# Splitting the LSTM step of an eight-core kernel by state half: a gate bank, sum, tanh and cell chain for each 128 rows

**Profiler page.** One profiled execution on the slowest core, in us unless ns is written; L12 is line 12 of the kernel. 1 busy time (PEld: TensorE's weight loads), 2 busy tenths in 40 slices (PEclk: granted clock), 3 DMA queues, 4 the chain that ended last, 5 costly groups with the idle time before them and its releaser, 6 DMA issues.

```text
span 1262.7 us, 52611 instructions; the slowest of 8 cores (1248.4 to 1262.7 us)
## 1 busy us (share of the span) xinstructions
PE 1065.4 (84%) x21756; PEld 895.9 (71%) x21756; DVE 839.0 (66%) x5958; ACT 494.3 (39%) x2165; POOL 11.1 (1%) x26
## 2 busy tenths in 40 slices
PE   6687777887877788878999999898899998886876
PEld 2376667776644455558999999886799997775774
DVE  1577776667777777777666666676766667676445
ACT  2334334223445545544444443222345442222541
POOL 1000000000000000000000000000000000000000
PEclk9555555555555555555555555555555555555787
DMA  9300000000399979956132332101024432110650
GB/s 268 127 3 3 3 2 3 3 2 19 90 274 259 258 217 284 276 177 252 69 136 74 132 135 103 55 17 69 16 94 192 147 137 103 69 69 3 218 188 3
DMA packets 39708, 143.63 MB, mean 114 GB/s; under 512 B 4440, under 2 KB 5096, under 8 KB 31021
## 3 DMA queue, kind: packets, MB, share of 16 engines
q1 hardware_dynamic: 39197, 139.63, 34.2%
q0 software_dynamic: 272, 0.66, 0.2%
HBM read 114.84 MB, written 25.43 MB: 111 GB/s over the span
## 4 chain that ended last, share of the span: by engine, by line
PE 39%; DVE 28%; issue 11%; ACT 11%; DMA 8%; SPq 1%; DVEq 1%; POOL 0%; POOLq 0%
PE GIFG L1381 12%; DVE WORK L861 9%; PE GIFG L1386 8%; DMA EW<-in_factors 7%; PE DP L1453 7%; PE AP L1453 5%; ACT TG L603 5%; ACT CELL L607 4%; DVE CELL L851 4%; DVE H L866 4%; DVE EW L1321 3%; DVE XP L976 2%; DVE H L869 2%; ACT XP L639 1%; PE GO L1386 1%
## 5 line engine op out<-in xcount | busy, mean ns | idle before, releaser
L1381 PE MATMUL GIFG<-H,WL 128*128 128x1 f16 x6144 | 244.7, 167 | 111.0 <-DVE H L866 103.9
L1381 PEld LDWEIGHTS GIFG<-H,WL 128*128 128x128 f16 x6144 | 203.8, 105 | 143.6 <-DVE H L866 128.9
L603 ACT ACTIVATE TG<-CELL 128x6 f32<-128x6 f32 x512 | 90.7, 177 | 532.1 <-DVE CELL L851 531.6
L1386 PE MATMUL GIFG<-H,WH 128*128 128x2 f16 x6144 | 234.8, 165 | 0.1
L1386 PEld LDWEIGHTS GIFG<-H,WH 128*128 128x128 f16 x6144 | 203.4, 104 | 0.0
L851 DVE TENSOR_REDUCE CELL<-GIFG 128x6 f32<-128x12 f32 x512 | 97.4, 190 | 132.4 <-PE GIFG L1386 130.1
L861 DVE SCALAR_TENSOR_TENSOR WORK<-TG 128x2 f32<-128x2 f32 x1024 | 146.4, 180 | 34.8 <-ACT TG L603 12.1
L866 DVE SCALAR_TENSOR_TENSOR H<-TG,CELL 128x2 f16<-128x2 f32 x512 | 81.3, 159 | 114.3 <-ACT CELL L607 114.3
L861 DVE DVE_READ_ACCUMULATOR WORK<-TG 128x1 f32 x1024 | 136.0, 163 | 0.0
L1395 PEld LDWEIGHTS GIFG<-XP,IDH 128*128 128x128 f16 x512 | 68.3, 133 | 90.9 <-DVE CELL L851 48.7
L1453 PE MATMUL AP<-QH,EW 128*128 128x115 f16 (+2 forms) x960 | 126.5, 258 | 5.0 <-issue 5.0
(11 more groups left out here) (275 smaller groups left out, 1979.7 us busy)
## 6 DMA issues: line engine op xcount, KB each, us to landing
EW<-split_weights SPq DMA_DIRECT2D x66, 1024.0 KB, 7.2
EW<-in_stream SPq DMA_DIRECT2D x48, 512.0 KB, 6.8
split_weights<-EW SPq DMA_DIRECT2D x48, 512.0 KB, 8.4
EW<-in_factors SPq DMA_DIRECT2D x32, 256.0 KB, 7.1
EW<-in_factors SPq DMA_DIRECT2D x8, 512.0 KB, 14.0
EW<-in_resident SPq DMA_DIRECT2D x8, 512.0 KB, 14.1
EW<-in_tmpw SPq DMA_DIRECT2D x6, 256.0 KB, 9.9
EW<-in_resident SPq DMA_DIRECT2D x2, 256.0 KB, 14.5
```

The lines of the kernel that those rows point to most:

```text
L603: A_.activation(TG[:, 0:6], PRE, ACT.Tanh, scale=1.0 / 128).then_inc(l_gate, 1)
L1381: PE.matmul(bank[:, 2 * (pos - at):2 * (pos - at) + 1], wh(WL, c, pos), h[:, 2 * c:2 * c + 1], start=False, stop=False)
L1386: ins = PE.matmul(bank[:, 2 * (pos - at):2 * (pos - at) + 2], wh(WH, c, pos), h[:, 2 * c:2 * c + 2], start=False, stop=last and c == C - 1)
```

**Starting point.**

| what | value |
|---|---|
| time, median of 3 runs | 1266.15 us (1265.96 to 1272.1) |
| span of the profiled execution (slowest of 8 cores) | 1262.7 us (the cores: 1248.4 to 1262.7 us) |
| PE busy | 1065.4 us (84%) |
| DVE busy | 839.0 us (66%) |
| ACT busy | 494.3 us (39%) |
| chain that ended last | PE 39%, DVE 28%, issue 11%, ACT 11%, DMA 8% |
| L603, tanh of i, f, g read from PSUM, x512 | 177 ns each |
| L605, tanh of o read from SBUF, x512 | 202 ns each |
| L607, tanh of the cell value read from PSUM, x512 | 157 ns each |
| L866 (high part of the new state) in 800 to 900 us | 47 |

**Reference program.**

```python
def _L1_cond_ref(x, h0, Wx, Wh, b):
    Hdim = h0.shape[1]
    x_proj = jnp.einsum('ntd,df->ntf', x, Wx) + b

    def step(carry, xp_t):
        prev_h, prev_c = carry
        h_bar = xp_t + prev_h @ Wh
        i = jax.nn.sigmoid(h_bar[:, 0:Hdim])
        f = jax.nn.sigmoid(h_bar[:, Hdim:2 * Hdim])
        o = jax.nn.sigmoid(h_bar[:, 2 * Hdim:3 * Hdim])
        g = jnp.tanh(h_bar[:, 3 * Hdim:4 * Hdim])
        next_c = f * prev_c + i * g
        next_h = o * jnp.tanh(next_c)
        return ((next_h, next_c), next_h)
    ...
    _, hs = jax.lax.scan(step, (h0, c0), xs)
    return jnp.swapaxes(hs, 0, 1)
```

**Change tried.** The gates are ordered so that i, f and g of the first state half lie in a bank of their own (`LGA`), those of the second half in another (`LGB`) and both o gates in a third (`LGO`). For each half there is an own sum, tanh, multiply-add with accumulation, tanh of the cell value, and write of the high part, each with its own semaphore. TensorE's low-weight products for half 0 of the old state wait for that half's high part alone. The sums go into columns 8 and up of the gate banks, and cell value and its tanh (`DC`, `TC`) go from PSUM to SBUF. The bank of each group is filled anew once its tanh has been taken, where before it was once its sum had been taken. The start-up code, which used the old banks as scratch space, uses the new ones.

```diff
@@ -103,7 +103,7 @@
-GATE_AT = [0, 1, 2, 3, 6, 7, 4, 5]
+GATE_AT = [0, 2, 6, 1, 3, 7, 4, 5]
@@ -328,14 +328,15 @@
         H16 = [sb(f"H16{i}", [P, C * 2], F16) for i in range(2)]
         HF0 = sb("HF0", [P, C])
 
-        TG, PREO, WORK = sb("TG", [P, GC + C]), sb("PREO", [P, C]), sb("WORK", [P, 2 * C])
+        TG = sb("TG", [P, 4 * C])
+        TOG, WORK, DC, TC = (sb(n, [P, w]) for n, w in (("TOG", C), ("WORK", 2 * C), ("DC", C), ("TC", C)))
 
         DP = [ctx.enter_context(nc.psum_tensor(f"DP{i}", [P, 512], F32)) for i in range(DB)]
         AP_ = [ctx.enter_context(nc.psum_tensor(f"AP{i}", [P, 512], F32)) for i in range(AB)]
 
-        GIFG, GO, CELL = (ctx.enter_context(nc.psum_tensor(n, [P, 512], F32)) for n in ("GIFG", "GO", "CELL"))
-        PRE, DC, TC = CELL[:, 0:6], CELL[:, 8:8 + C], CELL[:, 16:16 + C]
-        CS = TG[:, 6:8]
+        LGA, LGB, LGO = (ctx.enter_context(nc.psum_tensor(n, [P, 512], F32)) for n in ("LGA", "LGB", "LGO"))
+        GATES3 = ((LGA, 0, 3), (LGB, 3, 3), (LGO, 6, 2))
+        CS = TG[:, :].rearrange("p (c k) -> p c k", c=C)[:, :, 3]
 
         s_cond, s_w1, s_base, s_rows, s_late, x_first, x_in, s_gen = (
             sem(n) for n in ("s_cond", "s_w1", "s_base", "s_rows", "s_late", "x_first", "x_in", "s_gen"))
@@ -357,8 +358,9 @@
             sem(n) for n in ("h_row", "r_row", "hs_ready", "sq", "xn_row", "u_add"))
         p_in, p_out, hb_full, hs_tanh, n_row = (sem(n) for n in ("p_in", "p_out", "hb_full", "hs_tanh", "n_row"))
         out_row, st_out, x2_hi, x2_lo = (sem(n) for n in ("out_row", "st_out", "x2_hi", "x2_lo"))
-        l_ifg, l_o, l_sum, l_sumo, l_gate, l_cell, l_tanh, l_c, l_hi, l_h, l_lo = (
-            sem(n) for n in ("l_ifg", "l_o", "l_sum", "l_sumo", "l_gate", "l_cell", "l_tanh", "l_c", "l_hi", "l_h", "l_lo"))
+        l_pre, l_sum, l_gate = ([sem(f"{n}{x}") for x in "abo"] for n in ("l_pre", "l_sum", "l_gate"))
+        l_cell, l_tanh, l_hi = ([sem(f"{n}{x}") for x in "ab"] for n in ("l_cell", "l_tanh", "l_hi"))
+        l_h, l_lo = sem("l_h"), sem("l_lo")
 
         V, A_, PE, G = nc.vector, nc.scalar, nc.tensor, nc.gpsimd
         block = ctx.enter_context(nc.Block())
@@ -599,12 +601,14 @@
             def step(t):
                 n = t + 1
 
-                act.wait_ge(l_sum, n)
-                A_.activation(TG[:, 0:6], PRE, ACT.Tanh, scale=1.0 / 128).then_inc(l_gate, 1)
-                act.wait_ge(l_sumo, n)
-                A_.activation(TG[:, 8:10], PREO[:, :], ACT.Tanh, scale=1.0 / 128)
-                act.wait_ge(l_cell, n)
-                A_.activation(TC, DC, ACT.Tanh, scale=0.5).then_inc(l_tanh, 1)
+                for c in range(C):
+                    act.wait_ge(l_sum[c], n)
+                    A_.activation(TG[:, 4 * c:4 * c + 3], (LGA, LGB)[c][:, 8:11], ACT.Tanh, scale=1.0 / 128).then_inc(l_gate[c], 1)
+                act.wait_ge(l_sum[2], n)
+                A_.activation(TOG[:, :], LGO[:, 8:10], ACT.Tanh, scale=1.0 / 128).then_inc(l_gate[2], 1)
+                for c in range(C):
+                    act.wait_ge(l_cell[c], n)
+                    A_.activation(TC[:, c:c + 1], DC[:, c:c + 1], ACT.Tanh, scale=0.5).then_inc(l_tanh[c], 1)
 
             def hi(part, stage, dst, cols, scale=1.0, i=0, rows=P):
                 at = d_at(part, stage, i)
@@ -790,7 +794,8 @@
             V.drain()
             h0v = H16[0][:, :].rearrange("p (c v) -> p c v", v=2)
             V.tensor_copy(h0v[:, :, 0], HF0[:, :])
-            done(l_hi)
+            V.drain().then_inc(l_hi[0], 1)
+            V.drain().then_inc(l_hi[1], 1)
             V.tensor_tensor(h0v[:, :, 1], HF0[:, :], h0v[:, :, 0], ALU.subtract)
             done(l_lo)
             dve.wait_ge(s_lnp, 1)
@@ -847,27 +852,24 @@
                 hv = HT[q % 2][:, 0:C * width].rearrange("p (c s) -> p c s", c=C)[:, :, t - WINDOWS[q][0]]
                 h16 = H16[n % 2][:, :].rearrange("p (c v) -> p c v", v=2)
 
-                def total(dst, bank, m):
-                    return V.tensor_reduce(dst, bank[:, 0:2 * m].rearrange("p (m v) -> p m v", v=2), AX.X, ALU.add)
-
-                dve.wait_ge(l_ifg, n)
-                total(PRE, GIFG, 6).then_inc(l_sum, 1)
-                dve.wait_ge(l_o, n)
-                total(PREO[:, :], GO, 2).then_inc(l_sumo, 1)
-
-                dve.wait_ge(l_gate, n)
+                for (bank, _, m), ready, summed in zip(GATES3, l_pre, l_sum):
+                    dve.wait_ge(ready, n)
+                    V.tensor_reduce(bank[:, 8:8 + m], bank[:, 0:2 * m].rearrange("p (m v) -> p m v", v=2), AX.X,
+                                    ALU.add).then_inc(summed, 1)
+
                 for c in range(C):
-                    gates, values = (TG[:, o:o + 4].rearrange("p (a c) -> p c a", c=C)[:, c, :] for o in (0, 4))
-                    ins = V.scalar_tensor_tensor(WORK[:, 2 * c:2 * c + 2], gates, 1.0, values, ALU.add, ALU.mult,
-                                                 accum_out=DC[:, c:c + 1])
-                ins.then_inc(l_cell, 1)
-
-                dve.wait_ge(l_tanh, n)
-                V.scalar_tensor_tensor(h16[:, :, 0], TG[:, 8:10], 1.0, TC, ALU.add, ALU.mult).then_inc(l_hi, 1)
-                V.scalar_tensor_tensor(hv, TG[:, 8:10], 1.0, TC, ALU.add, ALU.mult).then_inc(l_h, 1)
+                    dve.wait_ge(l_gate[c], n)
+                    V.scalar_tensor_tensor(WORK[:, 2 * c:2 * c + 2], TG[:, 4 * c:4 * c + 2], 1.0, TG[:, 4 * c + 2:4 * c + 4],
+                                           ALU.add, ALU.mult, accum_out=DC[:, c:c + 1]).then_inc(l_cell[c], 1)
+
+                dve.wait_ge(l_gate[2], n)
+                for c in range(C):
+                    dve.wait_ge(l_tanh[c], n)
+                    V.scalar_tensor_tensor(h16[:, c, 0:1], TOG[:, c:c + 1], 1.0, TC[:, c:c + 1], ALU.add, ALU.mult).then_inc(l_hi[c], 1)
+                V.scalar_tensor_tensor(hv, TOG[:, :], 1.0, TC[:, :], ALU.add, ALU.mult).then_inc(l_h, 1)
                 dve.wait_ge(l_h, n)
                 V.tensor_tensor(h16[:, :, 1], hv, h16[:, :, 0], ALU.subtract).then_inc(l_lo, 1)
-                V.tensor_scalar(CS, DC, 0.5, None, ALU.mult).then_inc(l_c, 1)
+                V.tensor_scalar(CS, DC[:, :], 0.5, None, ALU.mult)
 
@@ -1376,36 +1378,35 @@
                     o = OFF["Wh_ifo"] + c * 768 + m * P if m < 6 else OFF["Wh_g"] + c * 256 + (m - 6) * P
                     return w[:, o:o + P]
 
-                def low(bank, pos, at):
-                    for c in range(C):
-                        PE.matmul(bank[:, 2 * (pos - at):2 * (pos - at) + 1], wh(WL, c, pos), h[:, 2 * c:2 * c + 1],
-                                  start=False, stop=False)
-
-                def high(bank, pos, at, last):
-                    for c in range(C):
-                        ins = PE.matmul(bank[:, 2 * (pos - at):2 * (pos - at) + 2], wh(WH, c, pos), h[:, 2 * c:2 * c + 2],
-                                        start=False, stop=last and c == C - 1)
+                def low(bank, at, m, c):
+                    for k in range(m):
+                        ins = PE.matmul(bank[:, 2 * k:2 * k + 1], wh(WL, c, at + k), h[:, 2 * c:2 * c + 1], start=False, stop=False)
                     return ins
 
-
-                for bank, at, m, summed in ((GIFG, 0, 6, l_sum), (GO, 6, 2, l_sumo)):
+                def high(bank, at, m, c):
+                    for k in range(m):
+                        ins = PE.matmul(bank[:, 2 * k:2 * k + 2], wh(WH, c, at + k), h[:, 2 * c:2 * c + 2],
+                                        start=False, stop=c == C - 1 and k == m - 1)
+                    return ins
+
+                for (bank, at, m), read in zip(GATES3, l_gate):
                     if t:
-                        pe.wait_ge(summed, t)
+                        pe.wait_ge(read, t)
                     o = t * 2 * GC + 2 * at
                     PE.matmul(bank[:, 0:2 * m], IDH[:, :], XP[:, o:o + 2 * m], start=True, stop=False)
 
-                pe.wait_ge(l_hi, n)
-                for pos in range(6):
-                    low(GIFG, pos, 0)
+                for c in range(C):
+                    pe.wait_ge(l_hi[c], n)
+                    for gates in GATES3[0:2]:
+                        low(*gates, c)
                 pe.wait_ge(l_lo, n)
-                for pos in range(6):
-                    ins = high(GIFG, pos, 0, pos == 5)
-                ins.then_inc(l_ifg, 1)
-                for pos in range(6, 8):
-                    low(GO, pos, 6)
-                for pos in range(6, 8):
-                    ins = high(GO, pos, 6, pos == 7)
-                ins.then_inc(l_o, 1)
+                for gates, ready in zip(GATES3[0:2], l_pre):
+                    high(*gates, 0)
+                    high(*gates, 1).then_inc(ready, 1)
+                for c in range(C):
+                    low(*GATES3[2], c)
+                high(*GATES3[2], 0)
+                high(*GATES3[2], 1).then_inc(l_pre[2], 1)
 
```

(10 more changed lines are left out.)

**After the run.** The edit saved 3.0% of the run time.

The kernel after takes 1226.8 us (1225.76 to 1229.5, 4 runs) against 1266.06 us before: a ratio of 0.9703, 95% interval 0.9667 to 0.974, or 39 us less.

What follows compares the result with a forecast made beforehand. The prediction took the recurrence of 512 dependent steps, about 2.08 to 2.2 us each, to bound the kernel. 125 x 0.13 + 290 x 0.08, about 40 us, plus a little elsewhere, gave 1222 us, range 1190 to 1262.

Steps and rivals of the forecast that it cites:

- moving the cell value: Cell tanh, now read from SBUF: estimated to cost 0.02 us more per step, from 177 against 202 ns.
- The early low-weight products: TensorE: six of twelve products run before the second half's high part; 0.56 us becomes 0.49, low part binding, saving 0.07 us.
- The multiply-adds by halves: VectorE: the first half's multiply-add runs while the second half's gates are still on their way, saving 0.08 us.
- the 0.13 us of the forecast: Net saving forecast for a step that nothing else holds up, counted for 125 steps.
- the weight splitting: 96 steps where a 0.74 us VectorE piece ends just before the sum: claimed to gain nothing.
- the chunks: Some 290 steps in which TensorE is nearly full: claimed to gain 0.08 us each.
- The way to slower: VectorE's other pieces delay the sums by 0.1 us in most steps; about 1300 us; chance of slower 0.12.

**Why the time came out near the forecast, though one term was missed.**

**The main cause is where the cell values lie; the split comes second.** With the cell value and its tanh moved from PSUM to SBUF in the kernel before, and nothing else changed, the kernel took 1243.25 us against 1266.94 us beside it: 24 of the change's 39 us. The split on top of it brought the other 16 us (to 1226.8). The split with the cell values left in PSUM was not run, so it is not shown that the two shares simply add up.

The read of VectorE's accumulator, which ends the multiply-add, fell from 163 to 83 ns, and the second of a step's two reads lies in the chain; it ended 0.10 us earlier. The cell tanh rose from 157 to 203 ns, so 0.05 us of an undisturbed step were left (the undisturbed step is the 10th percentile of the intervals between steps: 2.048 us before, 1.999 with the cell values moved). The Trainium skill, "Perfetto Trace Analysis", section Optimizing Scalar/DVE Operations, says that an instruction's access overhead, as time that the engine is busy, is about 60 ns for VectorE on SBUF against 125 on PSUM, and about 93 ns for ScalarE on SBUF against 51 on PSUM. The trace agrees in both directions, with 80 ns less for the accumulator read and 46 ns more for the tanh.

**The step of the forecast that failed: moving the cell value was counted only as a loss.** The forecast named 0.02 us for the dearer tanh, taken from two other tanhs with 177 and 202 ns; it measured 0.046 us. It did not ask what the accumulator read gains, whose result moves too, though it quoted both of a step's reads for another purpose. That term, 0.10 us a step in the other direction, was the largest of all.

**The early low-weight products: right, a little smaller.** Forecast were 0.07 us, because six of twelve products can run before the second half's high part and the low part of the state then binds. The low part does bind: in the median undisturbed step of the slowest core it ends 0.50 us after the first high part began, and the high-weight products begin 0.06 us later. With the products held until the second high part, by a single wait, the undisturbed step is 1.915 us and the kernel takes 1238.0 us; with the change 1.866 us and 1226.8 us. So 0.05 us in an undisturbed step, and 11 us.

**The multiply-adds by halves: right.** Forecast were 0.08 us, since only the second one stands after the second half's gates. With the gates and multiply-adds by halves, but one cell tanh and one high part for both, the second accumulator read ends 0.58 us after the second half's sum began, in the median undisturbed step of the slowest core. In the kernel before with the cell values in SBUF it is 0.67 us after the one sum. The second half's sum itself starts 0.52 us after the first weight load of the high-weight products in the kernels before and after, as the forecast said.

Own cell tanhs and high parts brought no shorter time beside this. With one cell tanh and one high part for both halves, and one wait before it, the kernel took 1225.2 us, though its undisturbed step is longer (1.907 against 1.866 us). The kernel after has a second wait before its first high part, which may cost some of what the early products give (0.10 us from the first cell tanh to that high part, 0.03 us where one wait stands before it). No run took it out there, so what own cell tanhs and high parts are worth without it stays open.

**How the gain spread over the steps: errors that offset each other, and luck.** The undisturbed step gained 0.18 us (2.048 to 1.866), not the 0.13 us of the forecast, but far fewer steps got it. Before, 73% of the steps lay less than 25 ns above the undisturbed length; after, 27%. The first sum now stands 0.36 us after the first weight load of the high-weight products, where the joint one stood at 0.52 us, and VectorE's other pieces reach past that. On core 1, 185 of 511 steps have their first sum more than 0.15 us late, where there were 31, and in 168 of the 185 it starts right behind another piece of VectorE. In these late steps the path from the first sum to the next first weight load of the high-weight products is 1.466 us in the median; in the late steps of before it was 1.524, and 1.475 with the cell values moved and nothing split. They are not the same steps, but by these medians the split gains next to nothing where a piece holds the sums up. The mean step fell by 0.068 us, 34 us over 511 steps.

By stages, in the mean of the cores, the first 112 steps gained 8.8 us, 0.08 each where 0.13 was forecast. The 128 steps of the weight splitting gained 4.6 us, where the forecast gave nothing to 96 of them. The last 271, in the chunks, gained 21.0 us, 0.08 each as forecast. Its reason there, that TensorE is nearly full, fits the trace of core 1: in the median step of the chunks the first low-weight product begins 0.29 us after the first high part, in an undisturbed one 0.22 us. But moving the cell values alone had given 5.4, 3.0 and 10.9 us of these three gains in its profiled execution. So more than half of the gain came from a term that the forecast had as a loss, and that the total came out near is in part luck.

**The weight splitting: the ordinary step as forecast, the stretch not.** The forecast gave these steps nothing, because a 0.74 us piece on VectorE ends just before the sum. Their median length stayed at 2.06 us. With a piece of 0.28 us in its place, in one run, ordinary steps fell to 1.87 us, and to 1.97 us where TensorE has 1.02 us of factor products: the piece does hold them up. But the kernel's time did not change (1228.3 us), and the stretch became 4 us shorter in the mean of the cores. The forecast had not seen that the stretch also hangs on TensorE's waits for factors from memory: they took 12.9 us of it in the kernel after and 16.1 us with the lighter piece, and 22.7 us on the core that was slowest then.

**The way to slower** (an extra sum, an extra write and more waits delay most steps) was no empty fear. The late sums came, in 185 of 511 steps on core 1 and so not in most. And with TensorE made to wait for both high parts in turn before its first low-weight product, the kernel took 1266.0 us, as much as before: 28 us of that loss were the second wait, and 11 us the products that then start late.

**What to carry to other kernels.**

In a chain of small dependent instructions, ask of each operand which memory it lies in and which engine reads or writes it: here moving two 128x2 values was worth 24 us, and the whole restructuring around them 16 us more. Drop a wait that another wait before the same instruction already covers, above all on the engine that the chain hangs on. And count how many steps are free to take a gain: here the first sum was wanted 0.16 us earlier, and it came late in 185 steps instead of 31.

**What the runs showed of the hardware that was not expected.**

- An accumulator read of 128x1 takes 163 ns into PSUM and 82 to 83 ns into SBUF.
- A second wait before an instruction cost 0.06 to 0.07 us here, even where its semaphore was raised earlier than that of the other. With one cell tanh and one high part for both halves, the high part on VectorE followed the tanh after 0.102 us with two waits (for the o gates and for the tanh) and after 0.032 us with the wait for the tanh alone (medians of the undisturbed steps). With the low-weight products held until the second high part, TensorE's first weight load of them began 0.348 us after the first high part with two waits and 0.285 us with one.
- Each such wait is an instruction of its own: the profile pages of the first pair count 55172 instructions with two waits and 54660 with one, 512 fewer, one a step, and those of the second pair 56708 against 56196. In the trace of the first pair's run with two waits this instruction's record begins only 0.04 us after the tanh has ended and 0.066 us before the high part. The Trainium skill, "Perfetto Trace Analysis", section Identifying Dependency Chains, says that an instruction that waits on several engines may get such semaphore instructions ahead of it. The trace shows them, with these counts, also where both semaphores are raised by the same engine.
- Taking the second wait away was worth 22 us in the first pair (1247.7 to 1225.2) and 28 us in the second (1266.0 to 1238.0).
